# An interaction tower on one core: the split's first part sooner, z3's sum and two turns later, one place more for products and one less for B tiles

## The chip, the cores and the metric

The kernel runs on one core of one Trainium2 chip. Five engines work side by side: TensorE (PE, matmuls), VectorE (DVE), ScalarE (ACT), GpSimd (POOL, here only indirect gathers) and SyncE (SP, here only DMA issues). The metric is the device time of one execution in microseconds. What a measurement of it can tell is taken as 0.3%.

## What is computed

24 embeddings of 16 numbers are gathered for each of 1024 samples; three layers of pairwise products with X0 (the embeddings) follow, each summed over the embedding dimension into z; z and 16 dense numbers go through a small MLP.

```python
e = jnp.stack([tbl_0[ids[:, 0]], ..., tbl_23[ids[:, 23]]], axis=1)      # 1024 x 24 x 16
def _cin_forward(X0, Ws):
    F_ = X0.shape[1]
    Xk = X0
    outs = []
    for W in Ws:                                                        # W0, W1, W2, 64 outputs each
        H_prev = Xk.shape[1]
        Wr = W.reshape(F_, H_prev, W.shape[1])
        Xk = jnp.einsum('bfd,bhd,fho->bod', X0, Xk, Wr)
        outs.append(Xk.sum(axis=2))
    return jnp.concatenate(outs, axis=1)
z = _cin_forward(e, (W0, W1, W2))
h = jnp.concatenate([z.reshape(z.shape[0], -1), dense_ctx], axis=1)
h = jnp.maximum(h @ W_top1 + b_top1, 0.0)
h = jnp.maximum(h @ W_top2 + b_top2, 0.0)
y = h @ W_top3
```

## The kernel before

The 1024 samples are 8 blocks of 128, each of two units of 64: units u = 0 to 15. Everything is ordered by hand around one loop over 192 slots, `at`, twelve to a unit. TensorE, ScalarE and VectorE each run their own copy of that loop, and tables (`FILL_AT`, `SUM_AT`, `TURN_AT`, ...) say at which slot what else is issued. Semaphores tie the engines together; each engine works strictly in its own order.

**Layer 2, the bulk.** In slot `12 u + q` TensorE contracts one tile of products (`contract`, L913: two matmuls into the two halves of the rows, four records in the trace). VectorE makes that tile ahead of it in two instructions (`multiply`, L694), prod = ta x tb. VectorE's loop counts in groups g of three slots. Tiles of products have two places, `prod[:, g % 2]`, so group g waits until group g - 2 is contracted. `ta` holds x1 (layer 1's result) spread over the partitions, two units of it, in four parts i; `tb` holds X0 spread likewise, three units of it, in three parts j. Both are filled by DMAs from SP's queue: for each unit first three loads of `tb` from `x0d` (L367, 512 KB each), then, once x1 of the unit is copied, eight loads of `ta` from `x1s` (L382, 256 KB each), each pair behind the products that read that part two units earlier. `tb`'s loads wait for the products of three units earlier.

**Layer 1, for a coming unit.** POOL gathers a block's embeddings into `emb`. They are split in three bf16 parts: ScalarE copies the first (`split_high`, L420), VectorE subtracts (`split_rest`, L666), ScalarE copies the second (`split_mid`, L426), VectorE subtracts again (`split_low`, L672). TensorE turns the parts (`turn_xp`, L851), ScalarE copies them (`copy_xp`, L435). Then five steps a block: TensorE fills PSUM with pair sums (`fill`, L871, and L867 for the joint step of both units), ScalarE squares them (`square`, L441; the first also gives `x0c`, L447, stored to `x0d`), TensorE sums the squares with W0 (`sum_up`, L897, joint L901) into x1, which ScalarE copies to `x1s` (`copy_x1`, L466) and VectorE reduces to z1 (`reduce_z1`, L700). `turn_x0` (L923) turns X0 once more for layer 3 after z1 of both units.

**Layer 3 and the MLP.** x2 is copied (`copy_x2`, L472), transposed (`turn_x2`, L941), and multiplied with X0 (`grams`, L950). For a batch of two blocks, or one, with base slot b: at b + 5 `layer3` (L969), whose halves ScalarE copies (`copy_z3b`, L522) and VectorE adds (`add_z3`, L706); at b + 8 and b + 10 `top1` (L983), which waits for that sum; at b + 17 `top2`, at b + 20 `top3`. b is 48, 96, 144 and 168.

**The tables that the change touches.** `TURN_AT`: the slot of a block's turn. `SPLIT_LEAD`: how many slots ahead of it ScalarE has `split_high`; `split_mid` stands two slots behind. `REST_LEAD` and `LOW_LEAD` are VectorE's. A slot becomes a group of VectorE's loop by

```python
def due(at):
    return (at + 4 + NJ - 1) // NJ
```

so VectorE has a step about one group later than the slot, and runs ahead of TensorE by as much as the places for products allow.

## Time and profile before

| | us |
|---|---|
| runs before, median of 3 | 355.73 |
| lowest, highest | 354.98, 355.75 |
| profiled execution, device time | 356.01 |
| its span in the profile | 354.1 |
| TensorE busy | 335.1 (95%) |
| VectorE busy | 280.2 (79%) |
| ScalarE busy | 161.9 (46%) |
| GpSimd busy | 180.2 (51%) |
| largest group on TensorE: L913, 768 records | 191.3 |
| largest group on VectorE: L694, 360 records | 222.2 |

Times in all rows count from the start of the span. The page gives sums over the span; the timeline gives single stretches in order of time, with merged instructions of one line in one row. A matmul's end is modelled, and matmuls overlap, so that a TensorE row's duration is best compared with that of another row of the same line and count. Where a row ends in brackets, the engine stood idle before it for that long, and the name behind the arrow is what ended the wait.

### The profile page before, as it was taken

The page shows a single profiled execution, that of the slowest core. Times are in us where ns is not written, and L with a number is a line of the kernel's source. Part 1 is how long each engine was busy: PE and PEld are TensorE (multiplying, and loading weights), DVE is VectorE, ACT ScalarE, POOL GpSimd, SP SyncE. Part 2 cuts the span into 40 slices and gives each one's busy share as a digit, 9 for nine tenths or more (in the row PEclk, how much of TensorE's full clock was granted, in tenths as well). Part 3 has the DMA queues.
Part 4 walks back from the last instruction along what each step waited for, and adds up shares of the span by engine and source line. Part 5 has one row for each costly group of instructions (what it writes and reads, how often), then busy time and mean ns, then how long its engine had stood idle before and what let it go on. Part 6 is the DMA issues. An engine that isn't in the chain of part 4 may idle for free.

```text
span 354.1 us, 7283 instructions
## 1 busy us (share of the span) xinstructions
PE 335.1 (95%) x2865; PEld 150.8 (43%) x2865; DVE 280.2 (79%) x468; ACT 161.9 (46%) x261; POOL 180.2 (51%) x174
## 2 busy tenths in 40 slices
PE   2789999989999999999999999999999999999977
PEld 2652333333334544543333543543333543535536
DVE  4866899589969874899879593998889597887931
ACT  1047346338543645356434654356444654134222
POOL 5777777777777797777777798730000000000000
PEclk9999999999999999999999999999999999999999
DMA  5960797999899969996999679927995769900000
GB/s 125 169 107 11 174 243 171 230 236 243 213 246 243 252 158 240 233 238 142 253 249 251 154 173 263 233 68 185 264 260 148 168 177 262 247 3 2 2 0 4
DMA packets 38709, 62.35 MB, mean 176 GB/s; under 512 B 11744, under 2 KB 16732, under 8 KB 38676
## 3 DMA queue, kind: packets, MB, share of 16 engines
q1 hardware_dynamic: 32046, 58.62, 68.4%
q0 software_dynamic: 5440, 1.40, 3.3%
q10 hardware_dynamic: 1190, 1.88, 2.2%
q8 instruction: 23, 0.38, 0.5%
q14 instruction: 10, 0.08, 0.1%
HBM read 28.94 MB, written 1.48 MB: 86 GB/s over the span
## 4 chain that ended last, share of the span: by engine, by line
PE 73%; POOL 13%; issue 6%; ACT 3%; DMA 2%; DVE 1%; ACTq 0%; DVEq 0%
PE ps L913 41%; POOL emb L401 13%; PE ps L897 6%; PE ps L983 3%; PE ps L995 3%; PE ps L950 3%; PE ps L871 3%; PE ps L969 3%; PE ps L941 2%; PE ps L851 2%; DMA emb<-in_tbl_dram,ids_sb 2%; PE ps L901 1%; PE ps L1004 1%; PE ps L923 1%; PE ps L867 1%
## 5 line engine op out<-in xcount | busy, mean ns | idle before, releaser
L694 DVE TENSOR_TENSOR prod<-ta,tb 128x512 f32<-128x512 f32 x360 | 222.2, 689 | 1.8 <-PE ps L913 1.8
L401 POOL DMA_INDIRECT emb<-in_tbl_dram,ids_sb x170 | 180.0, 1059 | 54.1 <-issue 51.5
L913 PE MATMUL ps<-prod,w 128*64 128x512 f32 x768 | 191.3, 598 | 1.0 <-DVE prod L694 0.9
L913 PEld LDWEIGHTS ps<-prod,w 128*64 128x64 f32 x768 | 54.9, 136 | 90.3 <-issue 49.3
L441 ACT ACTIVATE sq<-ps 128x1024 f32<-128x1024 f32 x40 | 40.7, 1024 | 16.8 <-PE ps L871 12.0
L897 PE MATMUL ps<-sq,w 128*64 128x512 f32 x128 | 33.6, 602 | 0.0
L666 DVE TENSOR_TENSOR rest<-emb,parts 128x384 f32<-128x384 f32 (+1 forms) x9 | 6.6, 736 | 27.7 <-ACT parts L420 27.7
L435 ACT ACTIVATE xp<-ps 72x1024 bf16<-72x1024 bf16 x15 | 14.5, 1015 | 28.8 <-PE ps L851 28.8
L498 ACT ACTIVATE gram<-ps 128x400 f32<-128x400 f32 x30 | 13.5, 501 | 22.5 <-PE ps L950 20.2
L871 PE MATMUL ps<-xp,sel 72*64 72x512 bf16 x128 | 20.2, 385 | 1.4 <-ACT x0c L447 0.8
L488 ACT ACTIVATE x2t<-ps 128x512 f32<-128x512 f32 x15 | 9.0, 598 | 27.4 <-PE ps L941 27.0
L472 ACT ACTIVATE x<-ps 128x512 f32<-128x512 f32 x16 | 9.6, 597 | 17.2 <-PE ps L913 16.8
L700 DVE TENSOR_REDUCE z1h<-ps 128x32 f32<-128x512 f32 x16 | 10.9, 682 | 8.2 <-ACT x1s L466 8.2
L950 PEld LDWEIGHTS ps<-bd,x2t 64*64 64x64 f32 x512 | 11.6, 132 | 12.9 <-issue 12.9
L479 ACT ACTIVATE bd<-ps,consts 128x384 f32<-128x384 f32 x32 | 16.6, 596 | 0.7 <-ACT x0c L447 0.4
L694 DVE TENSOR_TENSOR prod<-ps,tb 128x512 f32<-128x512 f32 x24 | 14.6, 678 | 1.3 <-PE ps L840 1.3
L950 PE MATMUL ps<-bd,x2t 64*64 64x100 f32 x512 | 14.7, 252 | 0.6 <-ACT x2t L616 0.6
L447 ACT ACTIVATE x0c<-ps 24x1024 f32<-24x1024 f32 x15 | 15.0, 998 | 0.0
L466 ACT ACTIVATE x1s<-ps 128x512 f32<-128x512 f32 x16 | 9.5, 596 | 11.6 <-PE ps L901 8.4
L420 ACT ACTIVATE parts<-emb 128x384 bf16<-128x384 f32 (+1 forms) x9 | 7.0, 777 | 16.0 <-DVE emb L660 10.6
L897 PEld LDWEIGHTS ps<-sq,w 128*64 128x64 f32 x128 | 8.2, 135 | 13.3 <-issue 10.5
L706 DVE TENSOR_TENSOR zb<-ps,z3b 64x256 f32<-64x256 f32 (+1 forms) x5 | 1.8, 363 | 14.8 <-ACT z3b L522 14.8
(88 smaller groups left out, 250.4 us busy)
## 6 DMA issues: line engine op xcount, KB each, us to landing
ta<-x1s SPq DMA_DIRECT2D x120, 256.0 KB
tb<-x0d SPq DMA_DIRECT2D x45, 512.0 KB, 7.3
emb<-in_tbl_dram,ids_sb POOLq DMA_INDIRECT x170, 2.5
x0d<-x0c ACTq DMA_DIRECT2D x15, 96.0 KB
w<-in_W_slots_dram SPq DMA_DIRECT2D x2, 384.0 KB
wt<-in_W_top_dram SPq DMA_DIRECT2D x1, 512.0 KB
ta<-in_tbl_dram ACTq DMA_DIRECT2D x5, 78.1 KB
w<-in_W_tiles_dram SPq DMA_DIRECT2D x1, 384.0 KB, 9.5
```

What stands on the lines that cost most here:

```text
L401: pool.indirect_dma_start(emb[:, k % NEMB, f, :], None, t[f"tbl_{SLOTS[f]}"], bass.IndirectOffsetOnAxis(ap=ids_sb[:, F * k + f:F * k + f + ...
L435: nc.scalar.activation(*turned_half(k, h), ACT.Copy).then_inc(xp_copied, 1)
L441: nc.scalar.activation(sq[:, s, :, :], sums(bank), ACT.Square).then_inc(squared, 1)
L447: nc.scalar.activation(x0c[:, :].rearrange("f (p n) -> f p n", p=2), ps[0:F, FB:FB + 2, :], ACT.Copy).then_inc(x0_copied, 1)
L479: ins = nc.scalar.activation(bd[:, :, j, 0:F], ps[:, x0t_bank(k), 0:4 * NP * F].rearrange("r (a f) -> r a f", f=F), ACT.Copy, scale=mask[: ...
L498: ins = nc.scalar.activation(*gram_half(ul, e), ACT.Copy)
L694: nc.vector.tensor_tensor(prod[:, g % 2, j, cols], a0(i)[:, p, :] if u == 0 else ta[:, u % 2, i, cols], tb[:, u % 3, j, cols], ALU.mult).t ...
L700: nc.vector.tensor_reduce(z1h[:, SH * u:SH * u + SH].rearrange("r (g s) -> r g s", g=NG), ps[:, x1_bank(u), :].rearrange("r (g d s) -> r g ...
L871: ins = nc.tensor.matmul(ps[H * v:H * v + H, bank + p, :], sel[0:FR, SEL + P * s + H * v:SEL + P * s + H * v + H], half(k, u, p), start=Tr ...
L897: ins = nc.tensor.matmul(ps[H * p:H * p + H, x1_bank(u), :], w0[:, s, :], sq[:, s, p, :], start=s == order[0], stop=s == order[-1])
L913: ins = nc.tensor.matmul(ps[H * p:H * p + H, X2B + u % 2, :], w1[:, q, :], prod[:, g % 2, j, NH * p:NH * p + NH], start=q == 0, stop=q == ...
L950: ins = nc.tensor.matmul(ps[H * p:H * p + H, M1 + e, n * g:n * g + n], x2t[r, u % 2, g, H * p:H * p + H], bd[r, a, :, :].rearrange("r j f ...
```

## The change

Four things are changed.

- Places: `prod` gets three (`NRING = 3`), `tb` two units instead of three. The memory taken is the same.
- The order on SP's queue: for units from 3 on, the three loads of `tb` are issued behind the eight of `ta`, and wait for the products of two units earlier, all twelve.
- The tables: blocks 2 and 3 turn three slots later (29, 50), and their fills and sums too. `SPLIT_LEAD` becomes `HIGH_LEAD` and `MID_LEAD`: ScalarE's first part stands 11 slots ahead of the turn for blocks 5 to 7 (5 before), 6 for block 4, 8 for block 2; the second part follows at 5 (3 before), 4 and 6. `X0T_AT` of block 2 goes from slot 47 to 50.
- VectorE adds z3 one group later.

```diff
-for k, fills_at, sums_at in [(1, [8, 10, 12, 14, 16], [11, 13, 15, 17, 19]), (2, [29, 31, 33, 35, 37], [32, 34, 36, 38, 40]),
-                             (3, [52, 54, 56, 58, 61], [54, 56, 58, 60, 63])
+for k, fills_at, sums_at in [(1, [8, 10, 12, 14, 16], [11, 13, 15, 17, 19]), (2, [32, 34, 36, 38, 40], [35, 37, 39, 41, 43]),
+                             (3, [55, 57, 59, 61, 64], [57, 59, 61, 63, 66])
...
-TURN_AT = {1: 6, 2: 26}
-TURN_AT |= {k: 24 * (k - 1) - 4 for k in range(4, NBLK)} | {3: 47}
-SPLIT_LEAD = {1: 7, 2: 7} | {k: 5 for k in range(3, NBLK)}
-
-REST_LEAD = SPLIT_LEAD | {k: 8 for k in range(3, NBLK)}
-LOW_LEAD = {1: 5, 2: 5} | {k: 4 for k in range(3, NBLK)}
-X0T_AT = {NC - 2: 0, 2 * NC - 2: 1, 47: 2} | {24 * k - 4: k for k in range(3, NBLK)}
+TURN_AT = {1: 6, 2: 29, 3: 50}
+TURN_AT |= {k: 24 * (k - 1) - 4 for k in range(4, NBLK)}
+
+HIGH_LEAD = {1: 7, 2: 8, 3: 7, 4: 6} | {k: 11 for k in range(5, NBLK)}
+MID_LEAD = {1: 5, 2: 6, 3: 4, 4: 4} | {k: 5 for k in range(5, NBLK)}
+
+REST_LEAD = {1: 7} | {k: 8 for k in range(2, NBLK)}
+LOW_LEAD = {1: 5} | {k: 4 for k in range(2, NBLK)}
+X0T_AT = {NC - 2: 0, 2 * NC - 2: 1, 50: 2} | {24 * k - 4: k for k in range(3, NBLK)}
...
-        tb = sb("tb", [P, 3, NJ, NT])
-        prod = sb("prod", [P, 2, NJ, NT])
+        tb = sb("tb", [P, 2, NJ, NT])
+        prod = sb("prod", [P, NRING, NJ, NT])
...
-            for u in range(1, NU):
+            def load_bs(u):
                 sp.wait_ge(x0_stored[u % 2], x0_stores(u))
-                if u > 2:
-                    sp.wait_ge(multiplied, products(u - 3, NC - 1))
+                if u > 1:
+                    sp.wait_ge(multiplied, products(u - 2, NC - 1))
                 for j in range(NJ):
                     load_b(u, j)
+
+
+            for u in range(1, NU):
+                if u < 3:
+                    load_bs(u)
                 sp.wait_ge(x1_copied, u + 1)
...
+                if u > 2:
+                    load_bs(u)
                 if u == 2:
                     load_top()
...
-                    if at == max(turned - SPLIT_LEAD[k], 0):
+                    if at == max(turned - HIGH_LEAD[k], 0):
                         split_high(k)
-                    if at == max(turned - SPLIT_LEAD[k] + 2, 1):
+                    if at == turned - MID_LEAD[k]:
                         split_mid(k)
...
-                    if g > 1:
-                        dve.wait_ge(contracted, NJ * (g - 2) + j + 1)
+                    if g >= NRING:
+                        dve.wait_ge(contracted, NJ * (g - NRING) + j + 1)
...
-                    if g == due(base + 5):
+                    if g == due(base + 5) + 1:
                         add_z3(b, k0, n)
```

Two places in the engines' orders. The first is SP's queue behind unit 2's loads of ta (first row); then follow the top weights, unit 3, unit 4 and the start of unit 5. Before:

```order
L382 DMA ta<-x1s 128x1x512 x8
L361 DMA wt<-in_W_top_dram 128x4x256
L362 DMA wt<-in_W_top_rows_dram 128x2
L363 DMA bt<-in_b_top_rows_dram 128x4
L364 DMA bt<-in_b_top_rows_dram 128x2
L367 DMA tb<-x0d 128x1x1024 x3
L382 DMA ta<-x1s 128x1x512 x8
L367 DMA tb<-x0d 128x1x1024 x3
L382 DMA ta<-x1s 128x1x512 x8
L367 DMA tb<-x0d 128x1x1024 x3
```

Now:

```order
L392 DMA ta<-x1s 128x1x512 x8
L366 DMA wt<-in_W_top_dram 128x4x256
L367 DMA wt<-in_W_top_rows_dram 128x2
L368 DMA bt<-in_b_top_rows_dram 128x4
L369 DMA bt<-in_b_top_rows_dram 128x2
L392 DMA ta<-x1s 128x1x512 x8
L372 DMA tb<-x0d 128x1x1024 x3
L392 DMA ta<-x1s 128x1x512 x8
L372 DMA tb<-x0d 128x1x1024 x3
L392 DMA ta<-x1s 128x1x512 x8
```

In each unit the three loads of tb have moved behind the eight of ta.

The second is VectorE from product 21 on (two instructions of L694 to a product): the reduction of x1(2) stands first, and the fifth row is products 24 to 26. Before:

```order
L700 TENSOR_REDUCE z1h<-ps 128x32
L694 TENSOR_TENSOR prod<-ta,tb 128x512 x6
L666 TENSOR_TENSOR rest<-emb,parts 128x16x24
L700 TENSOR_REDUCE z1h<-ps 128x32
L694 TENSOR_TENSOR prod<-ta,tb 128x512 x6
L672 TENSOR_TENSOR parts<-rest,parts 128x16x24
L694 TENSOR_TENSOR prod<-ta,tb 128x512 x30
L700 TENSOR_REDUCE z1h<-ps 128x32
L694 TENSOR_TENSOR prod<-ta,tb 128x512 x6
L666 TENSOR_TENSOR rest<-emb,parts 128x16x24
L700 TENSOR_REDUCE z1h<-ps 128x32
```

Now, the same stretch, products 24 to 26 in the fourth row:

```order
L712 TENSOR_REDUCE z1h<-ps 128x32
L706 TENSOR_TENSOR prod<-ta,tb 128x512 x6
L712 TENSOR_REDUCE z1h<-ps 128x32
L706 TENSOR_TENSOR prod<-ta,tb 128x512 x6
L678 TENSOR_TENSOR rest<-emb,parts 128x16x24
L706 TENSOR_TENSOR prod<-ta,tb 128x512 x6
L684 TENSOR_TENSOR parts<-rest,parts 128x16x24
L706 TENSOR_TENSOR prod<-ta,tb 128x512 x30
L712 TENSOR_REDUCE z1h<-ps 128x32
L706 TENSOR_TENSOR prod<-ta,tb 128x512 x6
L678 TENSOR_TENSOR rest<-emb,parts 128x16x24
```

The subtraction `rest` of block 2 stood ahead of product 24 and now stands ahead of product 27; the reduction that it shared the place with stays ahead of product 24. Block 3's moves from product 45 to 48, and the reductions of x1(4) and x1(5) move from products 42 and 45 to 45 and 48.

Of the kernel before, what the change touches and what calls it, by code (L numbers as in the profile page):

```python
# [80 lines left out]
SUM_AT = {(1, JOINT): 1, (1, 0): 2, (1, 1): 3}  # L81
for k, fills_at, sums_at in [(1, [8, 10, 12, 14, 16], [11, 13, 15, 17, 19]), (2, [29, 31, 33, 35, 37], [32, 34, 36, 38, 40]),
                             (3, [52, 54, 56, 58, 61], [54, 56, 58, 60, 63])
                             ] + [(k, [24 * k - 24 + c for c in (1, 3, 5, 8, 13)], [24 * k - 24 + c for c in (3, 5, 7, 11, 15)])
                                  for k in range(4, NBLK)]:
    FILL_AT |= {(2 * k + v, t): at for (v, t), at in zip(L1_STEPS, fills_at)}
    SUM_AT |= {(2 * k + v, t): at for (v, t), at in zip(L1_STEPS, sums_at)}
X1_AT = {u: SUM_AT[u, 1 if u % 2 else JOINT] for u in range(1, NU)}
SPREAD_AT = {2: NJ - 1, 3: 2 * NJ - 1}
TURN_AT = {1: 6, 2: 26}  # L90
TURN_AT |= {k: 24 * (k - 1) - 4 for k in range(4, NBLK)} | {3: 47}
SPLIT_LEAD = {1: 7, 2: 7} | {k: 5 for k in range(3, NBLK)}

REST_LEAD = SPLIT_LEAD | {k: 8 for k in range(3, NBLK)}
LOW_LEAD = {1: 5, 2: 5} | {k: 4 for k in range(3, NBLK)}
X0T_AT = {NC - 2: 0, 2 * NC - 2: 1, 47: 2} | {24 * k - 4: k for k in range(3, NBLK)}
BD_AT = {(0, j): NC - 1 + j for j in range(GRP)} | {(1, j): 2 * NC + 4 + j for j in range(GRP)}
# [12 lines left out]
def cin_tower(nc, t, out):  # L110
    with ExitStack() as ctx:
# [3 lines left out]
        def sem(name):  # L115
            return ctx.enter_context(nc.semaphore(name))
# [19 lines left out]
        ta = sb("ta", [P, 2, NI, NT])  # L136
        tb = sb("tb", [P, 3, NJ, NT])
        prod = sb("prod", [P, 2, NJ, NT])
        x2 = sb("x2", [P, 2, NH])
# [70 lines left out]
        a_loaded = [[sem(f"a_loaded_{n}_{i}") for i in range(NI)] for n in range(2)]  # L210
        b_loaded = [[sem(f"b_loaded_{n}_{j}") for j in range(NJ)] for n in range(3)]
        multiplied = sem("multiplied")
# [128 lines left out]
        def _(sp):  # L341
# [24 lines left out]
            def load_b(u, j):  # L366
                sp.dma_start(tb[:, u % 3, j, :],  # L367
                             t["x0d"][u, FU * j:FU * j + FU, :].unsqueeze(0).to_broadcast([HU, FU, NT])  # L368
                             ).then_inc(b_loaded[u % 3][j], 16)  # L369

            for u in range(1, NU):
                sp.wait_ge(x0_stored[u % 2], x0_stores(u))  # L372
                if u > 2:
                    sp.wait_ge(multiplied, products(u - 3, NC - 1))
                for j in range(NJ):
                    load_b(u, j)
                sp.wait_ge(x1_copied, u + 1)
# [28 lines left out]
        def _(act):  # L406
# [157 lines left out]
            for at in range(NC * NU):  # L564
# [13 lines left out]
                for k, turned in TURN_AT.items():  # L578
                    if at == max(turned - SPLIT_LEAD[k], 0):
                        split_high(k)  # L580
                    if at == max(turned - SPLIT_LEAD[k] + 2, 1):
                        split_mid(k)
# [48 lines left out]
        def _(dve):  # L631
# [43 lines left out]
            def multiply(u, i):  # L675
# [7 lines left out]
                for j in range(NJ):  # L683
                    if i == 0 and u > 0:  # L684
                        dve.wait_ge(b_loaded[u % 3][j], b_loads(u))
                    elif i == 0 and j > 0:
                        dve.wait_ge(b0_copied, j)
                    elif i == 0:
                        dve.wait_ge(b0_copied_v, 1)
                    if g > 1:  # L690
                        dve.wait_ge(contracted, NJ * (g - 2) + j + 1)
                    for p in range(2):
                        cols = slice(NH * p, NH * p + NH)
                        nc.vector.tensor_tensor(prod[:, g % 2, j, cols], a0(i)[:, p, :] if u == 0 else ta[:, u % 2, i, cols],  # L694
                                                tb[:, u % 3, j, cols], ALU.mult).then_inc(multiplied, 1)

# [114 lines left out]
        def _(pe):  # L811
# [94 lines left out]
            def contract(u, q):  # L906
# [347 lines left out]
```

## Rows read from the trace of the kernel before

**Rows 1.** The page: busy time by engine, and bytes moved in 40 slices.

```profile
PE 335.1 (95%) x2865; PEld 150.8 (43%) x2865; DVE 280.2 (79%) x468; ACT 161.9 (46%) x261; POOL 180.2 (51%) x174
...
GB/s 125 169 107 11 174 243 171 230 236 243 213 246 243 252 158 240 233 238 142 253 249 251 154 173 263 233 68 185 264 260 148 168 177 262 247 3 2 2 0 4
```

**Rows 2.** TensorE's timeline: start, duration, engine, line, what, records [idle before <-releaser].

```profile
69.53 2.75 PE L913 MATMUL ps<-prod,w 128*64 128x512 f32 x12
...
101.93 7.76 PE L913 MATMUL ps<-prod,w 128*64 128x512 f32 x28
...
157.33 1.03 PE L913 MATMUL ps<-prod,w 128*64 128x512 f32 x4
...
180.74 4.14 PE L913 MATMUL ps<-prod,w 128*64 128x512 f32 x12 [0.46 <-DVE prod L694]
...
186.22 6.18 PE L913 MATMUL ps<-prod,w 128*64 128x512 f32 x20
...
259.86 4.08 PE L913 MATMUL ps<-prod,w 128*64 128x512 f32 x12 [0.46 <-DVE prod L694]
...
265.27 6.00 PE L913 MATMUL ps<-prod,w 128*64 128x512 f32 x20
```

**Rows 3.** VectorE's timeline, before the turns of blocks 5 and 7.

```profile
168.56 7.48 DVE L694 TENSOR_TENSOR prod<-ta,tb 128x512 f32<-128x512 f32 x12
179.29 0.82 DVE L666 TENSOR_TENSOR rest<-emb,parts 128x384 f32<-128x384 f32 x1 [3.25 <-ACT parts L420]
...
258.40 0.81 DVE L666 TENSOR_TENSOR rest<-emb,parts 128x384 f32<-128x384 f32 x1 [3.42 <-ACT parts L420]
```

**Rows 4.** ScalarE's timeline, the first part of block 5's split.

```profile
178.41 0.85 ACT L420 ACTIVATE parts<-emb 128x384 bf16<-128x384 f32 x1
```

**Rows 5.** TensorE's timeline, 93 to 127.

```profile
93.36 1.09 PE L901 MATMUL ps<-sq,w 64*64 64x512 f32 x8
...
109.62 1.08 PE L851 MATMUL ps<-sel,parts 128*72 128x128 bf16 x16
...
111.02 1.94 PE L913 MATMUL ps<-prod,w 128*64 128x512 f32 x8
...
113.79 1.94 PE L913 MATMUL ps<-prod,w 128*64 128x512 f32 x8
...
126.81 0.60 PE L983 MATMUL ps<-za,wt1a 128*64 128x256 f32 x4
```

**Rows 6.** VectorE's timeline, before products 24 and 57.

```profile
72.08 0.80 DVE L666 TENSOR_TENSOR rest<-emb,parts 128x384 f32<-128x384 f32 x1 [4.37 <-ACT parts L420]
...
73.39 3.80 DVE L694 TENSOR_TENSOR prod<-ta,tb 128x512 f32<-128x512 f32 x6
...
122.20 0.42 DVE L706 TENSOR_TENSOR zb<-ps,z3b 64x256 f32<-64x256 f32 x1 [1.73 <-ACT z3b L522]
```

**Rows 7.** TensorE's timeline, 73 to 78.

```profile
73.53 0.56 PE L923 MATMUL ps<-sel,xp 72*128 72x24 bf16 x16 [1.25 <-DVE z1h L700]
...
76.99 0.66 PE L941 MATMUL ps<-consts,x 128*128 128x128 f32 x4
```

**Rows 8.** ScalarE's timeline, 71 to 96.

```profile
71.19 0.85 ACT L420 ACTIVATE parts<-emb 128x384 bf16<-128x384 f32 x1 [1.54 <-DMA emb<-in_tbl_dram,ids_sb]
...
75.14 0.60 ACT L472 ACTIVATE x<-ps 128x512 f32<-128x512 f32 x1 [1.38 <-PE ps L913]
...
95.45 0.59 ACT L466 ACTIVATE x1s<-ps 128x512 f32<-128x512 f32 x1
```

**Rows 9.** SP's timeline, issues for unit 4.

```profile
92.15 1.82 SPq L367 DMA_DIRECT2D tb<-x0d  x3
96.07 5.93 SPq L382 DMA_DIRECT2D ta<-x1s  x8
```

**Rows 10.** DMA queues, 104 to 117 (packets, MB, share of 16 engines).

```profile
q1 hardware_dynamic: 1246, 3.05, 100.6%
```

**Rows 11.** Line L367's DMAs, from issue to landing.

```profile
DMA to landing us min/median/max: 4.5/7.3/13.3
```

More of the change, by code:

```diff
@@ L104 @@
 TAIL = (7, 1, None)
+NRING = 3
 WARM = {"split": 5, "xp": 4, "x1": 2}
@@ L210, in cin_tower @@
         a_loaded = [[sem(f"a_loaded_{n}_{i}") for i in range(NI)] for n in range(2)]
-        b_loaded = [[sem(f"b_loaded_{n}_{j}") for j in range(NJ)] for n in range(3)]
+        b_loaded = [[sem(f"b_loaded_{n}_{j}") for j in range(NJ)] for n in range(2)]
         multiplied = sem("multiplied")
@@ L270, in b_loads @@
         def b_loads(u):
-            return 16 * (u // 3 + (u % 3 > 0))
+            return 16 * (u // 2 + u % 2)
         def half(k, u, p):
@@ L366, in load_b @@
             def load_b(u, j):
-                sp.dma_start(tb[:, u % 3, j, :],
+                sp.dma_start(tb[:, u % 2, j, :],
                              t["x0d"][u, FU * j:FU * j + FU, :].unsqueeze(0).to_broadcast([HU, FU, NT])
-                             ).then_inc(b_loaded[u % 3][j], 16)
-            for u in range(1, NU):
+                             ).then_inc(b_loaded[u % 2][j], 16)
+            def load_bs(u):
                 sp.wait_ge(x0_stored[u % 2], x0_stores(u))
-                if u > 2:
-                    sp.wait_ge(multiplied, products(u - 3, NC - 1))
+                if u > 1:
+                    sp.wait_ge(multiplied, products(u - 2, NC - 1))
                 for j in range(NJ):
                     load_b(u, j)
+            for u in range(1, NU):
+                if u < 3:
+                    load_bs(u)
                 sp.wait_ge(x1_copied, u + 1)
@@ L684, in multiply @@
                     if i == 0 and u > 0:
-                        dve.wait_ge(b_loaded[u % 3][j], b_loads(u))
+                        dve.wait_ge(b_loaded[u % 2][j], b_loads(u))
                     elif i == 0 and j > 0:
@@ L689, in multiply @@
                         dve.wait_ge(b0_copied_v, 1)
-                    if g > 1:
-                        dve.wait_ge(contracted, NJ * (g - 2) + j + 1)
+                    if g >= NRING:
+                        dve.wait_ge(contracted, NJ * (g - NRING) + j + 1)
                     for p in range(2):
                         cols = slice(NH * p, NH * p + NH)
-                        nc.vector.tensor_tensor(prod[:, g % 2, j, cols], a0(i)[:, p, :] if u == 0 else ta[:, u % 2, i, cols],
-                                                tb[:, u % 3, j, cols], ALU.mult).then_inc(multiplied, 1)
+                        nc.vector.tensor_tensor(prod[:, g % NRING, j, cols], a0(i)[:, p, :] if u == 0 else ta[:, u % 2, i, cols],
+                                                tb[:, u % 2, j, cols], ALU.mult).then_inc(multiplied, 1)
             def reduce_z1(u):
@@ L783, in _ @@
                         split_rest(k)
-                    if g == due(max(turned - LOW_LEAD[k], 1)):
+                    if g == due(turned - LOW_LEAD[k]):
                         split_low(k)
@@ L913, in contract @@
                     ins = nc.tensor.matmul(ps[H * p:H * p + H, X2B + u % 2, :], w1[:, q, :],
-                                           prod[:, g % 2, j, NH * p:NH * p + NH], start=q == 0, stop=q == NC - 1)
+                                           prod[:, g % NRING, j, NH * p:NH * p + NH], start=q == 0, stop=q == NC - 1)
                 ins.then_inc(contracted, 1)
```

## The prediction, made before the changed kernel ran

> **Words.** Slot n is the n-th of the 192 contractions on TensorE (L913, four records each), product n the pair of VectorE instructions (L694) that feeds it. A(u) and B(u) are unit u's eight loads into ta and three into tb; x1(u) is the copy L466 from which A(u) is read. Times are microseconds of the profiled execution.
>
> **What bounds the kernel now.** I read the page first: TensorE is busy for 335.1 of 354.1, VectorE for 280.2, and the DMA engines move 230 to 270 GB/s in most slices up to the 34th [rows 1]. So TensorE sets the time, and what can be won is time in which it is starved. The waits of TensorE name almost none after the start, so the next view is its timeline. One fed contraction takes 1.03 and three take 2.75, so the pitch is 0.86; five would take 4.47 [rows 2]. The three from 180.74 take 4.14, with 0.46 idle ahead of them, and the five from 186.22 take 6.18: 1.85 and 1.7 lost, of which the profile calls 0.46 idle. One block later it is 4.08 with 0.46, and 6.00: 1.8 and 1.5. The seven from 101.93 take 7.76 where six pitches and 1.03, 6.19, would do [rows 2]. The lost time is 3.55, 3.3 and 1.6; from slot 54 on I find no other such stretch. In them the two halves of a contraction come one behind the other as VectorE delivers them, at its own pace: 12 products' halves in 7.48, 1.25 a product [rows 3].
>
> Why VectorE is late there: at 176.04 it ends product 89 and then waits 3.25 for ScalarE's L420 before L666, and 3.42 one block later [rows 3]. L420 starts at 178.41 with no idle time ahead of it: its data were there, its place in ScalarE's order was late [rows 4]. With two places for products VectorE is never more than six slots ahead, and a stall of four microseconds eats that.
>
> **The change part by part.** Split sooner (blocks 5 to 7): ScalarE issues L420 eleven slots ahead of the turn instead of five. For block 5 that is six pitches, 5.2, or more ahead of 178.41 [rows 4], so it ends by 174.1. VectorE then finds L666 ready at 176.04: 3.25 and 3.42 of stall go, against losses of 3.55 and 3.3 on TensorE. What is late next is VectorE's own 1.25 against bursts at 0.86; I leave 0.2 of stagger at each place. Gain 3.35 and 3.1, together 6.4. Block 6 has no loss on TensorE: nothing. Bounds: 0 (another wait takes its place) and 6.85.
>
> Three places for products: no instruction more, six slots of lead become nine. It is cover, with no time of its own. z3's sum (L706) moves three products on. VectorE waited 1.73 for it at 122.20 [rows 6]; that wait goes, and TensorE had lost nothing by it. But top1 on TensorE waits for the sum, which now stands behind products 57 to 59; priced below.
>
> Block 2's turn three slots later. Before product 24 VectorE stood 4.37 for L420 [rows 6], which waited for the gather (ScalarE idle 1.54 on the DMA) [rows 8], and TensorE's L923 stood 1.25 for the reduction behind it [rows 7]. Now the reduction comes first: product 24 starts near 71.1 instead of 73.39, and L923 has no wait. Given back: the second part of the split (L426) now stands on ScalarE ahead of x2's copy L472, and waits for L666, which VectorE does only before product 27, near 75.5. L472, 75.14 before [rows 8], ends near 76.9, and L941 starts near 77.0, where it started before (76.99) [rows 7]. Net 0; bounds -1.2 and +0.5.
>
> Blocks 2 and 3 later, and B behind A: here the time goes. The joint sum for x1(4) moves from slot 36 to 39. It started at 93.36 [rows 5]. In front of it now stand three more contractions (2.6), L941 (0.6) and L950 (0.85): it starts near 97.4, and x1(4), 95.45 before [rows 8], near 99.0; A(4)'s first issue goes from 96.07 to about 99.7. B(4) was issued at 92.15, ahead of A(4) [rows 9]. It is now queued behind A(4) on SP: 8 loads of 256 KB and 3 of 512 KB, 3.67 MB, of which product 48 needs the ninth load and product 50 the last. SP's queue moved 3.05 MB in the 13 us from 104 to 117, full all along: 235 GB/s [rows 10]. 3.67 MB take 15.6, and I put 1.4 from the first issue to the first bytes (the shortest landing of 512 KB is 4.5 [rows 11], of which 2.2 are transfer at that rate; the first load is half as large). So B(4) lands near 112.3, 114.5 and 116.8.
>
> TensorE would have reached slot 48 at 107.7: 101.93 and seven pitches is 107.95, less 0.3 of small waits; the turn (L851, L923) that stood between 109.62 and 111.02 is now at slot 50 [rows 5]. It stands until product 48 is there, again at 49, and starts slot 50 at 117.5 (the last B tile and one instruction). Before, slot 50 started at 113.79 with the turn done [rows 5]. The turn then waits for L672 behind product 50 (118.8) and takes 1.4, so slot 51 starts near 120.3, where it was 114.7 (113.79 and a pitch): **5.6 lost**. This is net of the 1.6 that was lost from 101.93. Bounds: the fastest slices of the page reach 264 to 274 GB/s [rows 1]; at 268 the last tile is 1.9 sooner, 3.7 lost; at 215 it is 7.0. For a gain the eleven loads would have to take under ten microseconds.
>
> z3's sum again: top1 started at 126.81 [rows 5], 12.1 behind slot 51; sums and fills of 2.6 have moved out of that stretch, so it is reached near 129.8. VectorE, at 1.25 a product from 119.95 on, has product 59 at 130.0 and the sum at 130.4: 0.5 lost; bounds 0 and 1.5.
>
> The Trainium skill's page DMA: Bandwidth & Descriptors (Anatomy of one DMA) gives a DMA's time as about 2.0 us and its bytes over 436 GB/s, fitted on GpSimd's path. As an estimate, 3.67 MB would land 10.4 us after the issue, near 110.1, and the 5.6 lost would turn into 2 won. The trace does not agree: 235 GB/s with the queue full. I go by the trace.
>
> Units 6 and 8. x1(6) comes near 143, its loads by 160, and product 74 needs the last; slot 74, at 157.33 before [rows 2], falls near 163.4. Unit 7's loads follow to 175.7, unit 8's to 191.4; product 98 needs them, and slot 97 ends near 195 (192.40 before [rows 2]). Cost 0, with two to three microseconds of cover; behind that each microsecond of lateness costs one. Unit 3's B tiles also come after A(3), by 92.1, for slot 38 near 94.3: 0.
>
> **The sum**, against the profiled execution's 356.01 (its span 354.1 and 1.9 around it): +5.6 +0.5 -6.4 = -0.3, 355.7. The median of the runs before, 355.73, lies 0.28 under the profiled one, so I predict **355.4**.
>
> **Rivals.**
> 1. Unit 4's loads hurt less: TensorE stands less at slots 48 to 50. For it: slices near 270 GB/s, and x1(4) may come half a microsecond sooner. 2 to 3.5 less: 352.7. Chance 0.24.
> 2. Slower: B behind A is late for more than unit 4. The place is slots 72 to 98, where three units' loads (11.0 MB, 47 us at 235 GB/s) follow each other from 143 to 191 with hardly a gap. It decides once the rate there is under about 215 GB/s, or x1(6) is over 2 later than I have it: then products 86 and 98 come behind their slots, and most of the first 3.35 is not won. +2.5 to +3.3: 358.3. Against it: the cover above. Chance 0.22.
> 3. The change does not do what it says: the starved stretches stay, since VectorE is held by another wait. Both gains gone: 361.8; one gone: 358.6. Against it: VectorE had 7.48 of unbroken products ahead of each stall [rows 3]. Chance 0.08.
> 4. 436 GB/s hold, by which unit 4 costs nothing: 5.6 and 0.5 go and 2 is won, 347.3. No stretch of the trace moves over 274 [rows 1]. Chance 0.03.
>
> **How the numbers follow.** The forecast (354.2 to 356.8) has 0.43. The range leaves out rival 4, half of 3 and the ends of 1 and 2: 352.2 to 358.1. A difference of 0.3%, 1.07, is what a measurement here can tell: faster is under 354.66, slower over 356.80. Faster: rivals 1 and 4 and a fifth of the forecast, 0.35. Slower: rivals 2 and 3 less a tenth that stays small, 0.27. The rest, 0.38, is no difference.
>
> **What would show it.** In the changed kernel's profile: L666 of blocks 5 and 7 without a wait on L420; the starved ten contractions there over 3 us shorter; TensorE waiting for VectorE's products near 108 to 117 for over five microseconds, and VectorE for the loads of tb at product 48; B(4) issued near 106, behind A(4); the waits for z3's copy gone; L923 without its 1.25. The prediction is wrong if unit 4's last B tile is there by 114, if TensorE stands at another unit's start, or if the contractions near 180 keep a pitch of 1.2.

## The result: 360.1 us, slower, and where the time stands

| | before | changed |
|---|---|---|
| median of four runs each, us | 355.74 | 360.14 |
| lowest, highest | 354.98, 357.24 | 359.19, 361.75 |
| ratio, 95% interval | | 1.0123, 1.0074 to 1.0172 |
| profiled execution, its span | 356.01, 354.1 | 360.17, 357.9 |
| mean granted TensorE clock | 0.999 | 0.989 |

I had forecast 355.4, within 352.2 to 358.1. Ratios, here and below, leave out an execution that lies over 1.5% above the fastest of its kernel, which is one of e4's. The page of the changed kernel, to be held against [rows 1]:

```profile
PE 332.0 (93%) x2865; PEld 151.2 (42%) x2865; DVE 279.6 (78%) x468; ACT 161.7 (45%) x261; POOL 182.7 (51%) x174
...
PE   1789999989992999999999999999999999999986
...
PEclk9999999999998799999999999999999999999999
...
GB/s 124 167 108 15 187 239 173 224 246 254 56 158 256 266 183 15 134 254 283 209 244 239 265 131 265 206 256 118 130 267 285 168 147 251 224 214 2 2 0 4
```

TensorE is busy for 3.1 less than before and the span is 3.8 longer, so some seven microseconds more of it are idle. Most of that is in one slice, the 13th (digit 2); in it and the next the granted clock is below full.

Laid over each other by the starts of the same contractions (the changed kernel less the kernel before):

| slot | 48 | 51 | 72 | 84 | 89 | 98 | 104 | 105 | 137 | 146 | 152 | 153 | 191 |
|---|---|---|---|---|---|---|---|---|---|---|---|---|---|
| later by, us | 4.5 | 8.8 | 8.7 | 9.6 | 9.6 | 6.3 | 6.3 | 6.9 | 6.9 | 3.4 | 3.4 | 4.0 | 4.1 |

The sum by place: +8.8 at unit 4, +0.8 at unit 6, -3.3 and -3.4 in the two starved stretches, +0.6 twice at a `top1`.

**Unit 4.** TensorE's timeline; the last row before the gap is slots 44 to 47:

```profile
105.63 3.60 PE L925 MATMUL ps<-prod,w 128*64 128x512 f32 x16
115.57 4.32 PE L925 MATMUL ps<-prod,w 128*64 128x512 f32 x8 [6.34 <-DVE prod L706]
119.82 1.11 PE L953 MATMUL ps<-consts,x 128*128 128x128 f32 x4
120.87 1.28 PE L925 MATMUL ps<-prod,w 128*64 128x512 f32 x4
122.08 1.08 PE L863 MATMUL ps<-sel,parts 128*72 128x128 bf16 x16
...
123.48 1.08 PE L925 MATMUL ps<-prod,w 128*64 128x512 f32 x4
```

TensorE stands for 6.34, does slots 48 and 49, turns x2 (L953, which was L941), does slot 50 at 120.87, and begins slot 51 at 123.48. VectorE's timeline says what it stood for: product 48 comes 7.01 after the last step, 49 and 50 wait again, each for its part of `tb`.

```profile
90.75 11.41 DVE L706 TENSOR_TENSOR prod<-ta,tb 128x512 f32<-128x512 f32 x18 [3.42 <-issue]
...
114.73 1.29 DVE L706 TENSOR_TENSOR prod<-ta,tb 128x512 f32<-128x512 f32 x2 [7.01 <-issue]
116.53 1.33 DVE L706 TENSOR_TENSOR prod<-ta,tb 128x512 f32<-128x512 f32 x2 [0.51 <-DMA tb<-x0d]
118.66 1.29 DVE L706 TENSOR_TENSOR prod<-ta,tb 128x512 f32<-128x512 f32 x2 [0.79 <-DMA tb<-x0d]
```

And SP's queue and ScalarE's copy of x1(4) (they answer to [rows 9] and the last row of [rows 8]):

```profile
73.58 6.21 SPq L392 DMA_DIRECT2D ta<-x1s  x8
79.88 2.11 SPq L372 DMA_DIRECT2D tb<-x0d  x3
101.24 6.84 SPq L392 DMA_DIRECT2D ta<-x1s  x8
108.18 2.48 SPq L372 DMA_DIRECT2D tb<-x0d  x3
```

```profile
100.61 0.61 ACT L478 ACTIVATE x1s<-ps 128x512 f32<-128x512 f32 x1
```

B(4) leaves at 108.18 behind A(4), and its three parts are there at 114.7, 116.5 and 118.6, as VectorE's starts show; the profile has the landing of the first 6.5 after its issue. That these waits are for B(4), although the profile calls the longest "issue", is settled by e3 below. The first row of VectorE's shows the same one unit earlier: B(3), issued at 79.88, was not there for product 36 until 90.75 (its first part landed 10.8 after its issue). TensorE had to wait at slot 36 too, and what followed it came in halves:

```profile
91.59 1.15 PE L925 MATMUL ps<-prod,w 128*64 128x512 f32 x3 [0.77 <-DVE prod L706]
92.47 0.38 PE L879 MATMUL ps<-xp,sel 72*64 72x512 bf16 x1
92.58 0.59 PE L925 MATMUL ps<-prod,w 128*64 128x512 f32 x1
```

A second thing is in the rows of TensorE: two contractions at slots 48 and 49 take 4.32, L953 1.11 instead of 0.66. Windows over this place (us of the window, busy time of PE, PEld, DVE, ACT, POOL with counts, then granted clock, DMA share, GB/s):

```profile
108.00:115.00 7.00, 1.23 (x6) 0.14 (x2) 0.27 (x1) 0.66 (x2) 5.25 (x6) 0.96 1.01 259
115.00:118.00 3.00, 2.43 (x6) 0.94 (x8) 2.36 (x4) 0.00 (x0) 2.31 (x3) 0.50 1.02 241
118.00:121.00 3.00, 3.00 (x11) 1.06 (x10) 2.34 (x4) 0.03 (x1) 2.39 (x3) 0.50 1.06 261
121.00:124.00 3.00, 3.00 (x40) 1.73 (x40) 3.00 (x6) 1.37 (x2) 2.34 (x3) 0.95 1.08 278
```

The granted clock falls to 0.50, the lower level (1.2 GHz), near 114.5, while TensorE still stands (the mean of the first window is 0.96). It stays there to about 121.3 (0.95 in the last window), so that the first six microseconds of work behind the pause of 6.34 run at it.

**The starved stretches.** The rows that answer to 186.22 and 265.27 of [rows 2], and to 179.29 of [rows 3]:

```profile
187.96 4.46 PE L925 MATMUL ps<-prod,w 128*64 128x512 f32 x20
...
193.75 4.90 PE L925 MATMUL ps<-prod,w 128*64 128x512 f32 x20
```

```profile
270.19 4.51 PE L925 MATMUL ps<-prod,w 128*64 128x512 f32 x20
```

```profile
185.54 0.84 DVE L678 TENSOR_TENSOR rest<-emb,parts 128x384 f32<-128x384 f32 x1
```

The five behind a turn take 4.90 and 4.51 (6.18 and 6.00 before), and VectorE's subtraction has no wait, where it stood 3.25.

**`top1`.** In batches 1 and 2 z3's sum now stands behind a reduction that waits for x1's copy, and TensorE waits for the sum:

```profile
213.17 0.69 DVE L712 TENSOR_REDUCE z1h<-ps 128x32 f32<-128x512 f32 x1 [3.17 <-ACT x1s L478]
213.78 0.41 DVE L718 TENSOR_TENSOR zb<-ps,z3b 64x256 f32<-64x256 f32 x1
```

```profile
214.33 0.65 PE L995 MATMUL ps<-za,wt1a 128*64 128x256 f32 x4 [0.41 <-DVE zb L718]
```

### The profile page after: what moved, and what is told of

The parts are those of the page before. It is cut to its first block, busy times and chain, and to the rows that moved or that the text cites. A ratio compares the mean times of both kernels' runs of the same rounds, so it can differ in the third digit from the quotient of the medians.

```text
span 357.9 us, 7283 instructions
## 1 busy us (share of the span) xinstructions
PE 332.0 (93%) x2865; PEld 151.2 (42%) x2865; DVE 279.6 (78%) x468; ACT 161.7 (45%) x261; POOL 182.7 (51%) x174
## 4 chain that ended last, share of the span: by engine, by line
PE 77%; DVE 6%; DMA 5%; issue 5%; POOL 3%; ACT 2%; SPq 1%; DVEq 0%
PE ps L925 41%; PE ps L909 7%; DVE prod L706 5%; PE ps L883 4%; PE ps L995 4%; PE ps L1007 3%; PE ps L962 3%; DMA tb<-x0d 3%; PE ps L981 3%; POOL emb L413 3%; PE ps L913 2%; PE ps L953 2%; PE ps L863 2%; DMA emb<-in_tbl_dram,ids_sb 1%; PE ps L852 1%
## 5 line engine op out<-in xcount | busy, mean ns | idle before, releaser
L413 POOL DMA_INDIRECT emb<-in_tbl_dram,ids_sb x170 | 182.5, 1073 | 54.1 <-issue 51.5
L925 PE MATMUL ps<-prod,w 128*64 128x512 f32 x768 | 188.5, 602 | 7.1 <-DVE prod L706 7.1
L883 PEld LDWEIGHTS ps<-xp,sel 72*64 72x64 bf16 x128 | 6.4, 109 | 17.3 <-issue 12.8
```

Source lines behind the costliest of these rows:

```text
L413: pool.indirect_dma_start(emb[:, k % NEMB, f, :], None, t[f"tbl_{SLOTS[f]}"], bass.IndirectOffsetOnAxis(ap=ids_sb[:, F * k + f:F * k + f + ...
L883: ins = nc.tensor.matmul(ps[H * v:H * v + H, bank + p, :], sel[0:FR, SEL + P * s + H * v:SEL + P * s + H * v + H], half(k, u, p), start=Tr ...
L925: ins = nc.tensor.matmul(ps[H * p:H * p + H, X2B + u % 2, :], w1[:, q, :], prod[:, g % NRING, j, NH * p:NH * p + NH], start=q == 0, stop=q ...
```

## The experiments

Each kernel was compared with the kernel before on its own chip; ratios are to that. "Behind" and "first" say where B stands to A on SP's queue for units 3 and 4. Where two profiles are laid over each other, I count from the start of slot 0, which moves by up to 0.9 between them (2.2 in e7).

### e1_split_alone: the kernel before with the split's first part sooner

```diff
-                    if at == max(turned - SPLIT_LEAD[k], 0):
+                    if at == (turned - 11 if k > 4 else max(turned - SPLIT_LEAD[k], 0)):
```

> The kernel before with one edit: for blocks 5 to 7 the split's first part (L420) stands 11 slots ahead of the turn instead of 5. Two places for products, the order of loads and all else as before. Theory (the place of L420 alone starves TensorE at blocks 5 and 7): VectorE's waits of 3.25 and 3.42 us go, the ten contractions at each place lose under 1 us instead of 3.3 to 3.55, time 349.5 us (348.8 to 350.5). Rival (the third place for products is needed too, since VectorE is held by the contractions with two): at most 3 us less than before, over 352.7 us.

Measured: **349.39**, ratio 0.981 (0.9782 to 0.9839); before 356.13. Slots 89 to 98 take 10.8 and 137 to 146 take 10.4 (14.1 and 13.9 before), as in the changed kernel. Two places for products suffice for it. The gain of the change is this one move in ScalarE's order, for blocks 5 to 7, and 6.7 is what it is worth.

### e2_turns_back: the changed kernel with blocks 2 and 3 turned where they were

```diff
-TURN_AT = {1: 6, 2: 29, 3: 50}
+TURN_AT = {1: 6, 2: 26, 3: 47}
-HIGH_LEAD = {1: 7, 2: 8, 3: 7, 4: 6} | {k: 11 for k in range(5, NBLK)}
-MID_LEAD = {1: 5, 2: 6, 3: 4, 4: 4} | {k: 5 for k in range(5, NBLK)}
+HIGH_LEAD = {1: 7, 2: 7, 3: 5, 4: 6} | {k: 11 for k in range(5, NBLK)}
+MID_LEAD = {1: 5, 2: 5, 3: 3, 4: 4} | {k: 5 for k in range(5, NBLK)}
```

(with the fills, sums and the other leads of these two blocks). B stays behind A, z3's sum late.

> The changed kernel with the turns, fills, sums and leads of blocks 2 and 3 as before; tb's loads still behind ta's, three places for products, z3 late. Theory (unit 4's loads start 3 slots later and are too late for product 48; TensorE had 8.8 us of delay at slot 51): ta's loads for unit 4 start near 96 instead of 101.2, tb's last lands near 113, TensorE's delay at slot 51 falls from 8.8 to 2 to 3 us, time 353 to 355 us. Rival (the order of the loads costs all of it, whatever the turns): 358 to 360 us.

Measured: **354.29**, 0.9941 (0.9913 to 0.9968). A(4)'s first issue is at 95.4, the three parts of B(4) are there at 110.0, 112.1 and 113.8, and the granted clock keeps its full level at slot 48: TensorE waits for 0.46 and 0.35 only.

```profile
110.89 1.58 PE L925 MATMUL ps<-prod,w 128*64 128x512 f32 x4 [0.46 <-DVE prod L706]
112.83 1.68 PE L925 MATMUL ps<-prod,w 128*64 128x512 f32 x4 [0.35 <-DVE prod L706]
```

### e3_tb_first_34: the changed kernel with B first for units 3 and 4

```diff
-                if u < 3:
+                if u < 5:
                     load_bs(u)
...
-                if u > 2:
+                if u > 4:
                     load_bs(u)
```

> The changed kernel with one edit: for units 3 and 4 the three loads of tb are issued ahead of ta's eight again (from unit 5 on behind). Theory (queueing tb behind ta is what makes unit 3 and unit 4 late): no wait of 6 us at slot 48, no wait at slot 36, the clock stays at full, 349 to 351.5 us. Rival (the later turns alone make unit 4's ta late): TensorE still stands over 2 us at slot 48, time over 353 us.

Measured: **349.10**, 0.9811 (0.9769 to 0.9852), 11 under the changed kernel by an edit of two numbers. B(4) is issued at 93.06, its first part lands 4.8 later, and VectorE has no wait at products 48 to 50. The gap at slot 48 is gone:

```profile
104.58 5.32 PE L925 MATMUL ps<-prod,w 128*64 128x512 f32 x24
109.84 0.66 PE L953 MATMUL ps<-consts,x 128*128 128x128 f32 x4
110.42 1.08 PE L925 MATMUL ps<-prod,w 128*64 128x512 f32 x4
```

Counted from slot 0, slot 44 starts 1.6 sooner than in the changed kernel and slot 51 starts 11.2 sooner: 1.6 of the loss is unit 3's, the rest unit 4's.

### e4_warm: the changed kernel with matmuls in the gap

26 matmuls that nobody reads (L1023) behind slot 47 fill 5.35 of the gap.

```diff
+                if at == 4 * NC - 1:
+                    keep_warm(26, FB)
```

> The changed kernel with 26 matmuls of 472 columns (no result of theirs is used) behind slot 47's contraction, in the 6.3 us in which TensorE stands. Theory (part of the loss at slots 48 to 50 is the granted clock, which was 0.5 from 114.5 to 121.3): the granted clock stays at 1.0, slots 48 to 50 run 1.5 to 2 us shorter, time 358.2 to 358.8 us. Rival (the loads set slots 48 to 50 anyway, the clock costs nothing): within 0.4 us of the changed kernel, 360.1 us.

Measured: **362.69**, 1.017 (1.0096 to 1.0244), profiled 361.21. The local effect is there, and the time is not: neither the theory's 358.2 to 358.8 nor the rival's 360.1 was met.

```profile
115.00:118.00 3.00, 2.52 (x7) 0.46 (x6) 1.42 (x3) 0.00 (x0) 2.19 (x3) 1.00 1.04 252
118.00:121.00 3.00, 3.00 (x23) 1.57 (x23) 3.00 (x6) 0.60 (x1) 2.28 (x3) 1.00 1.07 260
```

```profile
114.37 1.58 PE L925 MATMUL ps<-prod,w 128*64 128x512 f32 x4 [0.87 <-DVE prod L706]
116.44 1.67 PE L925 MATMUL ps<-prod,w 128*64 128x512 f32 x4 [0.48 <-DVE prod L706]
...
121.64 1.08 PE L925 MATMUL ps<-prod,w 128*64 128x512 f32 x4
```

The clock is 1.00 where it was 0.50. Counted from slot 0, slot 48 itself started 1.6 sooner in this trace, since B(3) and so B(4) came sooner (product 48 at 113.53, not 114.73). From slot 48 to 51, while VectorE waits for B(4), TensorE takes 7.3 instead of 7.9; but in the changed kernel slot 50's product was there at 119.3 (its first half, 118.66 and 0.65) and the contraction began only at 120.87, here they are 118.5 and 118.63. So 1.4 to 1.5 of waiting behind slow work is gone at slot 50. At slot 51 less of it is left, since the turn ahead of it waits for VectorE's L684 too: from the end of L684 to slot 51 it takes 2.8 in the changed kernel and 1.75 here, so 1.1 there is the clock's. Slot 54 is 2.2 sooner, slot 60 1.3, slot 62 and slot 72 0.8, the last slot 0.5. What takes it back is idle time of 0.79 at 129.57, which the profile calls issue and which costs 1.0 by slot 55, and 0.4 more by slot 62; unit 6's start costs the same in both. Why the median is higher than the changed kernel's stays open; two of the four executions have a mean clock of 0.995 and take 364.2 and 366.0, the others (0.999 and 1.0) 361.2 and 360.3, within what the changed kernel takes. So the half clock is worth 1.5 at slot 50 and 1.1 at slot 51, and removing it this way gains nothing that shows at the end.

### e5_first_z3 and e6_first_z3_mid: towards a kernel that beats both

e5 is e3 with z3's sum where it was, e6 is e5 with block 2's second part two slots later on ScalarE, behind x2's copy.

```diff
-                    if g == due(base + 5) + 1:
+                    if g == due(base + 5):
```

```diff
-MID_LEAD = {1: 5, 2: 6, 3: 4, 4: 4}
+MID_LEAD = {1: 5, 2: 4, 3: 4, 4: 4}
```

> The changed kernel with tb's loads first for units 3 and 4 (as in the run with 349.1 us) and z3's sum at its old group. Theory (the sum, one group later, stands behind the reduction of x1(10) and x1(14) and holds top1 back 0.6 us at slots 104 and 152): slots 104 to 105 and 152 to 153 take 3.08 again instead of 3.68 each, time 1.2 us less, 347.9 us. Rival (VectorE's wait for z3's copy, which comes back, costs as much): 349.1 us.

> As the run before it (tb first for units 3 and 4, z3's sum at its old group), and block 2's second part of the split (L438) at slot 25 instead of 23, behind x2's copy. Theory (L438 waits for L678 with x2's copy behind it, so TensorE's L953 stands 1.4 us): that wait goes, 1.2 to 1.4 us less, 346.6 us. Rival (the turn of block 2 at slot 29 then waits for the split, or unit 3's tb takes the gain): 347.9 us.

Measured: e5 **348.91**, 0.9797 (0.977 to 0.9823); e6 **347.73**, 0.9768 (0.9745 to 0.9791); before 356.16. In e5 slots 104 to 105 and 152 to 153 take 3.08 again (3.68 in e3), the last slot, counted from slot 0, starts 0.8 sooner than in e3, and the medians, 0.2 apart, don't resolve it. The changed kernel has a wait of 1.42 for x2's copy:

```profile
76.97 0.66 PE L953 MATMUL ps<-consts,x 128*128 128x128 f32 x4 [1.42 <-ACT x L484]
```

In e6 it is gone:

```profile
73.17 2.79 PE L925 MATMUL ps<-prod,w 128*64 128x512 f32 x12
75.89 0.66 PE L953 MATMUL ps<-consts,x 128*128 128x128 f32 x4
76.48 1.94 PE L925 MATMUL ps<-prod,w 128*64 128x512 f32 x8
```

Slot 26 starts at 76.5 instead of 77.6, 1.5 sooner if both are counted from slot 0. Both medians are a microsecond above what I had put for them; the two waits went as put. e6 is the fastest kernel of this study: 8.4 under the kernel before.

### e8_places_first: the places alone, with the split

The changed kernel with old turns (as e2), z3's sum where it was and B first: what is left is the split sooner, three places for products and two units of `tb`.

> The changed kernel with turns of blocks 2 and 3, their leads and z3's sum as before and tb first for units 3 and 4; what is left of the change is L432 sooner for blocks 5 to 7, three places for products and two units' places for tb. Theory (the third place adds little where L432 no longer stalls VectorE; the split's place alone gave 349.4 us): 347.5 to 349.5 us, the stagger of 1.6 us at slots 44 to 47 partly gone. Rival (tb behind ta from unit 5 on still costs at units 6 and 8): over 350.5 us.

Measured: **350.63**, 0.9837 (0.981 to 0.9864). That is not below e1, which has two places. The stretch from 101.93 of [rows 2] is still there, 7.75 for seven contractions:

```profile
101.86 7.75 PE L925 MATMUL ps<-prod,w 128*64 128x512 f32 x28
```

So the third place bought nothing that shows, and my 347.5 to 349.5 was too low by the 1.6 that stay in that stretch. Nor does B behind A from unit 5 on hide a gain of it: from slot 24 to the last slot the kernel before loses 6.8 to e8 and 6.8 to e1. Three places with `tb` kept at three units were not run.

### e7, e9, e10 and e11: later turns alone, on the kernel before

e7 is the kernel before with the turns, fills and sums of blocks 2 and 3 and block 2's leads as in the changed kernel; block 3's split keeps its old leads on ScalarE (5 and 3).

```diff
-TURN_AT = {1: 6, 2: 26}
-TURN_AT |= {k: 24 * (k - 1) - 4 for k in range(4, NBLK)} | {3: 47}
+TURN_AT = {1: 6, 2: 29}
+TURN_AT |= {k: 24 * (k - 1) - 4 for k in range(4, NBLK)} | {3: 50}
```

> The kernel before with the turns, fills and sums of blocks 2 and 3 three slots later and block 2's leads with them; two places for products, three units' places for tb, tb first, L420 of blocks 5 to 7 at its old place, z3's sum too. Theory (the later turns are harmless as long as tb does not queue behind ta): within 1.5 us of before, 354.5 to 357 us, no wait over 1 us at slot 48. Rival (they alone delay unit 4): over 358 us.

Measured: **358.46**, 1.0071 (1.0041 to 1.01). Neither theory had it: counted from slot 0, slot 51 is 1.2 sooner than before, as the theory wanted, but slot 72 is 1.5 later. TensorE's timeline and the windows there:

```profile
150.53 1.08 PE L851 MATMUL ps<-sel,parts 128*72 128x128 bf16 x16
152.43 0.56 PE L923 MATMUL ps<-sel,xp 72*128 72x24 bf16 x16 [0.81 <-DVE z1h L700]
152.84 1.03 PE L1004 MATMUL ps<-wt,h 128*128 128x1 f32 x8
153.81 6.21 PE L913 MATMUL ps<-prod,w 128*64 128x512 f32 x20
```

```profile
154.00:155.00 1.00, 1.00 (x4) 0.27 (x4) 1.00 (x3) 0.09 (x1) 0.69 (x2) 0.50 1.05 263
155.00:156.00 1.00, 1.00 (x4) 0.24 (x2) 1.00 (x3) 0.00 (x0) 0.69 (x2) 0.50 1.04 246
```

Block 3's z1 now comes behind three more products (six instructions) on VectorE, so L923 waits 0.81 for it, and behind that the granted clock is at the lower level for some three microseconds: five contractions in 6.21 where 4.5 would do. Three more kernels test that: the same again; with L923 one slot later, so that a contraction stands ahead of its wait; and the same with the split sooner.

```diff
-X0T_AT = {NC - 2: 0, 2 * NC - 2: 1, 50: 2} | {24 * k - 4: k for k in range(3, NBLK)}
+X0T_AT = {NC - 2: 0, 2 * NC - 2: 1, 50: 2, 69: 3} | {24 * k - 4: k for k in range(4, NBLK)}
```

> The kernel of e7_late_turns once more, unchanged. In e7's profile TensorE stood 0.81 at L923 (block 3's turn of X0, slot 68) for z1's reduction, and the granted clock was 0.5 from about 154 to 157; the five contractions there took 6.21, where five at full clock take 4.5. Theory: the fall belongs to the kernel, it is there again, at slots 68 to 70 and nowhere else, and the median is again 357.5 to 359. Rival: it was an accident of that execution; then no fall is seen, slots 68 to 72 keep their pitch of 0.86, and the median is 355 to 356.5.

> The kernel of e7_late_turns with block 3's turn of X0 (L923) at slot 69 instead of 68: one contraction more stands ahead of its wait for z1's reduction. Theory: the pause of 0.81 behind the 16 short transposes of L851 is what the clock's fall followed; with a contraction of 0.86 in its place there is no pause, the clock stays at 1.0, and the time is 1.7 to 2.6 under that of e9_late_again: 355 to 356.5. Rival: the loss at slots 68 to 71 comes from something else (the short transposes themselves, VectorE or unit 6's loads): then it stays, and the time is that of e9_late_again within 0.5.

> The kernel of e7_late_turns with the split's first part 11 slots ahead for blocks 5 to 7 (the edit of e1_split_alone). Theory: the two do not touch each other, so the gain of e1, 6.7, comes in full on top of late turns: 6.5 to 7 under e9_late_again, 351 to 352.5; the stretches from slot 89 to 98 and from 137 to 146 take 10.8 and 10.4. Rival: with VectorE held elsewhere after later turns part of it is lost, less than 5.5 of gain.

| | median | ratio, interval | executions at a mean clock of 0.998 or more | of 0.99 to 0.995 |
|---|---|---|---|---|
| e9_late_again | 356.73 | 1.002, 0.9987 to 1.0052 | 7: 355.05 to 356.83 | 5: 357.57 to 359.83 |
| e10_late_x0 | 355.26 | 0.9969, 0.995 to 0.9989 | 11: 354.39 to 355.78 | 1: 357.9 |
| e11_late_split | 351.42 | 0.9854, 0.9821 to 0.9888 | 1: 349.65 | 5: 351.2 to 352.75 |
| the kernel before, beside them | 356.29 | | 16: 355.37 to 356.89 | 7: 356.83 to 358.22 |

e9's profiled execution has the fall again at the same place, but not every execution loses clock: all four of e7 did, five of e9's twelve did. (A mean of 0.99 is more than one such fall: in e7's profile there is a second in the third slice, near the start, and slot 0 starts 2.2 later. And kernels without this pause have executions at 0.995 too: two of seven of e2, two of four of e4, one of five of e5 and of e8, and 12 of the 42 of the kernel before over all experiments, which take some 1.3 longer than its others. No kept trace shows where the kernel before falls. So not each fall must lie at slot 68.) So my theory for e9, that the fall is always there, is wrong, and so is the rival, an accident of one execution: it comes in a share of them. With the pause filled (e10) one of twelve has a lower mean. Five of twelve (e9) is clear neither of that nor of the kernel before's seven of 23; what speaks for the pause is that three profiles of three have the fall right behind it, and that e7, e9 and e11 together have lost clock in 14 of 22 executions. Nor is such a pause enough: the 1.25 of [rows 7] and the 1.42 at 76.97 above had full clock behind them. In e10 the stretch reads

```profile
149.59 1.00 PE L1004 MATMUL ps<-wt,h 128*128 128x1 f32 x8
150.52 1.08 PE L913 MATMUL ps<-prod,w 128*64 128x512 f32 x4
151.53 0.56 PE L923 MATMUL ps<-sel,xp 72*128 72x24 bf16 x16
152.03 3.65 PE L913 MATMUL ps<-prod,w 128*64 128x512 f32 x16
```

e10 lies 1.5 under e9, where 1.7 to 2.6 was put; among executions at full clock alone it is 1.1, little more than the pause. Later turns with L923 moved gain 1.0 on the old order of loads (e10), without that move nothing (e9). e11 lies 5.3 under e9 where I had put 6.5 to 7; its stretches take 10.8 and 10.4 as expected, and its best execution, at full clock, is 349.65. Most of its executions carry the fall, so that the two medians compare different mixtures. Like with like, the difference is 6.6 at full clock (356.26 and 349.65) and 6.6 at 0.995 (358.0 and 351.4): the split's gain does come in full on top of later turns.

## Why the prediction was wrong, step by step

The step that failed is the term for unit 4: **5.6 lost** by its B tiles behind A. The mechanism, its place and the order of the waits were right; the size at slot 51 was 8.8, not 5.6. By its own steps:

| step | put | was | late |
|---|---|---|---|
| unit 3's B there for product 36 | in time | 90.75, TensorE waits 0.77 | |
| x1(4) copied | 99.0 | 100.61 | 1.6 |
| A(4)'s first issue | 99.7 | 101.24 | 1.5 |
| last tile of B(4) | 116.8 | 118.6 | 1.8 |
| slot 50 | 117.5 | 120.87 | 3.4 |
| slot 51 | 120.3 | 123.48 | 3.2 |

Of the 3.2 at slot 51, 1.8 is the last tile of B(4), 1.1 the granted clock, and 0.3 the time from the end of L684 to the start of the turn, which I had put at nothing. So two things were missed. **Unit 3's B tiles**: I costed them at 0 with "by 92.1, for slot 38 near 94.3". But a unit's first product needs its first B tile, not the last load, and needs it as early as VectorE runs ahead: slot 36, not 38. B(3) came too late for that: VectorE stood for 3.42 and TensorE for 0.77, slots 36 to 38 went in halves, and 1.6 was lost by slot 44 (e3 against the changed kernel), which moved x1(4) and all of A(4) and B(4) on by as much. The prediction had itself named "TensorE stands at another unit's start" as a sign of being wrong. The time of the loads themselves was right: 17.4 from the first issue to the last tile, put at 17.1. By the Trainium skill (DMA: Bandwidth & Descriptors, Anatomy of one DMA; a fit for one DMA on GpSimd's path, where these are eleven on SP's) it would have been 10.4 as an estimate; this trace does not agree. **The granted clock**: after TensorE had stood for 6.34 it was at half, so slots 48 and 49 and the turn of x2 ended 1.5 after slot 50's product was there, of which 1.1 is left at slot 51 (e4). I had priced every matmul at full clock, though the forecast itself had TensorE stand for five microseconds.

Two readings of the prediction were off without moving the forecast. [rows 1] shows at most 264 GB/s in a slice; the 274 of the bounds and of rival 4 is the mean from 250 to 260 of the same trace, and shorter pieces of it move more. And with the last tile at 110.1, the prediction's own steps give 1.1 won, not 2.

The other terms:

- Split sooner: -3.35 and -3.1 put, -3.3 and -3.4 measured, -6.7 in e1. Right, and rival 3 falls with it.
- Three places: cover without a time of its own, as put (e8).
- z3's sum: +0.5 at `top1` of batch 0 was put; there it is 0 (slots 54 to 66 take 24.7 both in the changed kernel and in e6, where the sum stands at its old place). It came at batches 1 and 2 instead, 0.6 each, because there the group it moved into begins with a reduction that waits for x1's copy. I had looked at one of the batches for all.
- Block 2: net 0 put, and slot 26 starts at 77.6 in both. L923's 1.25 is gone and 1.42 for x2's copy has taken its place, by the way that was described; e6 shows that it could be had for nothing.
- Units 6 and 8: 0 put. Unit 6 cost 0.8. Its B tiles came at 161.4, 163.3 and 165.2, where I had put the last "by 160", and VectorE had been ready for product 72 from 159.08. The loads were five late and the slots 3.2, and the cover of two to three was counted to product 74, not to 72:

```profile
161.39 1.29 DVE L706 TENSOR_TENSOR prod<-ta,tb 128x512 f32<-128x512 f32 x2 [2.32 <-issue]
```

  Unit 8 cost nothing.

The sum, corrected: 8.8 + 0.8 + 0.6 + 0.6 - 3.3 - 3.4 = 4.1, and the medians lie 4.4 apart. Rival 2 (slower, 358.3) had the direction and came nearer than the forecast, but its place was slots 72 to 98, where only the 0.8 was lost.

How the parts work on each other shows in four kernels that differ in turns and in the order of B and A (z3's sum, worth 1.2 in the traces, is late in three of them and not in e8):

| | B first | B behind A |
|---|---|---|
| old turns | e8 350.63, 0.9837 | e2 354.29, 0.9941 |
| later turns | e3 349.10, 0.9811 | changed 360.14, 1.0123 |

With old turns B behind A costs 3.7, of which 1.2 is z3's; with later turns it costs 11.0. Each part of the pair is bearable alone: with B first, later turns cost nothing (e3 lies 1.5 under e8, and their intervals overlap). Later turns start A(4) later, and B behind A makes the start of A(4) the start of everything.

## What to carry to other kernels

Before a load is put behind others on a queue, write down for every unit the first tile that the consumer touches and the moment at which the consumer, running ahead, first wants it; the last tile of one unit is the wrong question. Two moves that both delay the same chain can cost far more together than their costs alone add up to: try them apart. When a forecast has TensorE stand for microseconds, price what follows it at the lower clock as a second case, and read the clock's column first in any comparison of less than one per cent.

## What the runs showed of the hardware

- After 6.34 of idle TensorE's granted clock was 0.50 from about 114.5, before work began again, to about 121.3; all four executions of the changed kernel have a mean clock of 0.99. With matmuls in the gap it was 1.00 at that place (e4).
- A pause as short as 0.8, behind sixteen short transposes, was followed by the lower clock for some three microseconds in the profiles of e7, e9 and e11, worth about 1.7. All four executions of e7, five of twelve of e9 and five of six of e11 have a mean clock of 0.995 or less; with a contraction of 0.86 put into the pause, one of twelve. But the kernel before, which has no such pause there, is at 0.995 in 12 of 42, and pauses of 1.25 and 1.42 elsewhere had full clock behind them. So the pause makes the fall likelier as far as these counts go, and what else it needs is not settled.
- The DMA engines moved 241 to 278 GB/s between 108 and 124, and eleven loads of 3.67 MB on SP's queue took 17.4 from the first issue to the last landing.
